# A new order for the first half of each pass: paired convolutions first, the norm beside the attention steps, queries and keys ahead of the turned output

**Profile.** One profiled execution on the slowest core, in us unless ns is written; L12 is line 12 of the kernel. 1 busy time (PEld: TensorE's weight loads), 2 busy tenths in 40 slices (PEclk: granted clock), 3 DMA queues, 4 the chain that ended last, 5 costly groups with the idle time before them and its releaser, 6 DMA issues.

```text
span 1333.0 us, 23281 instructions
## 1 busy us (share of the span) xinstructions
PE 1158.4 (87%) x7552; PEld 883.5 (66%) x7553; DVE 716.5 (54%) x1762; ACT 440.1 (33%) x931; POOL 389.7 (29%) x428
## 2 busy tenths in 40 slices
PE   3878999899989998998999899989977899999930
PEld 2546677677767776776677677767756677777720
DVE  3425744764475357445644753474445366666647
ACT  0413323332433232323323322433232344444432
POOL 1402413140224023231503140232215433334334
PEclk8869999899989998998999899989987899999975
DMA  7001000000000010000000000000033133333347
GB/s 278 1 0 33 9 25 16 31 32 0 16 31 32 0 37 11 32 16 31 24 8 16 31 32 0 16 0 32 16 127 130 41 91 109 105 111 106 110 144 245
DMA packets 38908, 70.82 MB, mean 53 GB/s; under 512 B 6173, under 2 KB 28512, under 8 KB 36960
## 3 DMA queue, kind: packets, MB, share of 16 engines
q1 hardware_dynamic: 27456, 46.19, 10.7%
q0 software_dynamic: 6672, 17.45, 3.5%
q10 hardware_dynamic: 4752, 6.82, 1.4%
HBM read 44.00 MB, written 27.48 MB: 54 GB/s over the span
## 4 chain that ended last, share of the span: by engine, by line
PE 69%; DVE 13%; issue 7%; ACT 7%; POOL 3%; DMA 0%; DVEq 0%; ACTq 0%; POOLq 0%
PE ps L708 20%; PE ps L866 7%; PE ps L804 5%; PE ps L857 5%; PE ps L787 5%; PE ps L819 4%; PE ps L858 4%; PE ps L859 4%; PE ps L1027 4%; PE ps L778 2%; PE ps L1004 2%; PE ps L1006 2%; PE ps L1005 2%; DVE scores L1121 2%; DVE mx L1119 2%
## 5 line engine op out<-in xcount | busy, mean ns | idle before, releaser
L1148 DVE SCALAR_TENSOR_TENSOR gate<-gate,ps 128x512 f32<-128x512 f32 x64 | 44.0, 688 | 182.2 <-ACT gate L570 182.2
L396 POOL TENSOR_TENSOR vare<-mv,epsv 128x4 f32<-128x4 f32 x24 | 4.8, 199 | 441.6 <-DVE mv L1100 441.6
L531 ACT ACTIVATE pT<-ps 128x512 f32<-128x512 f32 x128 | 76.5, 597 | 166.5 <-PE ps L804 166.5
L708 PE MATMUL ps<-nT,attnw 128*128 128x512 f32 x256 | 119.9, 618 | 7.0 <-ACT nT L536 7.0
L866 PE MATMUL ps<-w,hidT 128*128 128x256 f32 x512 | 124.0, 385 | 0.4 <-DVE hidT L1152 0.4
L1119 DVE TENSOR_REDUCE mx<-ps 128x16 f32<-128x1024 f32 x64 | 78.3, 1223 | 73.7 <-PE ps L787 73.7
L857 PE MATMUL ps<-hdT,w 128*128 128x512 f32 x256 | 109.8, 429 | 7.0 <-DVE hdT_low L1349 4.1
L415 POOL TENSOR_TENSOR kM<-kT,colv 128x512 f32<-128x512 f32 x64 | 65.9, 1040 | 157.8 <-DVE kT L1139 75.7
L804 PE MATMUL ps<-ident,probs 128*128 128x128 f32 x512 | 83.1, 286 | 30.3 <-ACT pT L531 12.4
L524 ACT ACTIVATE probs<-scores 128x1024 f32<-128x1024 f32 x64 | 67.7, 1057 | 120.0 <-DVE scores L1121 120.0
L866 PEld LDWEIGHTS ps<-w,hidT 128*128 128x128 f32 x512 | 94.2, 190 | 14.4 <-DVE hidT L1152 0.8
(11 more groups left out here) (153 smaller groups left out, 2279.8 us busy)
## 6 DMA issues: line engine op xcount, KB each, us to landing
m<-sent SPq DMA_DIRECT2D x72, 130.0 KB, 2.1
xT<-in_x SPq DMA_DIRECT2D x32, 256.0 KB, 4.2
zg<-back SPq DMA_DIRECT2D x8, 1024.0 KB, 6.4
wu_whole<-in_ew SPq DMA_DIRECT2D x1, 4096.0 KB, 14.3
my<-y_mid SPq DMA_DIRECT2D x32, 128.0 KB, 2.4
out<-my ACTq DMA_DIRECT2D x16, 252.0 KB
y_mid<-y SPq DMA_DIRECT2D x7, 512.0 KB, 2.9
attnw<-in_attn_w ACTq DMA_DIRECT2D x1, 2048.0 KB, 11.2
```

Of the source, the lines that this page charges most:

```text
L531: act.activation(pT[:, c, :], ps[:, 2, :], ACT.Copy).then_inc(s_pT_a, 1)
L708: mm = pe.matmul(dst, left(c), right(c), start=(c == 0), stop=(c == chunks - 1))
```

**Starting point.**

| | before |
|---|---|
| time, median of 3 runs | 1334.62 us |
| profiled execution, its own time | 1334.96 us |
| its span | 1333.0 us |
| PE (TensorE) busy | 1158.4 us, 87% |
| DVE (VectorE) busy | 716.5 us, 54% |
| ACT (ScalarE) busy | 440.1 us, 33% |
| POOL (GpSimd) busy | 389.7 us, 29% |
| mean granted TensorE clock | 0.932 |

**Task.**

```python
# token front end
xb = pad(x).reshape(B, 63, 2, 256)
h = einsum('btki,oik->bto', xb, conv_w) + conv_b + xb.mean(axis=2)
h = layernorm(h) * ln_gamma + ln_beta
# attention A: 16 heads of 16, causal, with biases
n = layernorm(h)
q, k, v = n @ Wq.T + bq, n @ Wk.T + bk, n @ Wv.T + bv
h = h + merge(softmax(causal(q @ k.T / 4)) @ v) @ Wo.T + bo
# attention B, dense feed-forward and experts, all on one normalised input
x = layernorm(h)
hd = x + rmsnorm(merge(softmax(causal(xq @ xk.T / 4)) @ xv) @ wo) * attn_norm_w
dense = hd + rmsnorm((silu(hd @ w1) * (hd @ w3)) @ w2) * ff_norm_w
sparse = rmsnorm(sum over the top 2 of 8 experts) * moe_norm_w
out = h + dense + sparse
```

**Change tried.** On TensorE the four convolutions of the next group become two pairs, each pair in one bank, and stand around the first score of attention B in place of between its steps. Normalisation, queries and keys of attention A come right after the steps, ahead of the transposes and the projection of attention B's output; the values come behind that projection. The scores of attention B use two pairs of banks in turn (0 and 4), so a score is issued two steps ahead. The first norm leaves VectorE: ScalarE applies mean and deviation, and GpSimd gamma and beta; its second statistics and normalisation are placed between the attention steps. The mask is added to the scores by a product of 64 rows for each of the two banks, with the mask as weights and a widened identity as moving data, where it was a product of 128 rows with the identity as weights.

```diff
--- before.py
+++ after.py
@@ -114,9 +115,9 @@
         colv = s1("colv", [P, 6 + RR])
         qscale = s1("qscale", [P, 2])
         qbias = s1("qbias", [P, C, 2])
-        identr = s1("identr", [P, P], F32R)
-        maskr = s1("maskr", [P, C * R, SLOT], F32R)
-        mask = s1("mask", [P, SLOT])
+        identr = s1("identr", [P, C * R, SLOT], F32R)
+        maskr = s1("maskr", [P, P], F32R)
+        mask = s1("mask", [P, P])
         lower = s1("lower", [P, E * E])
         h = s1("h", [P, T, D])
         rt = s1("rt", [P, T, D])
 ...
@@ -276,7 +278,10 @@
             return isinstance(g, int) and g == (G - 1 if a else 0)
         def score_bank(a, g, j):
-            return 6 if alone(a, g) and j % 2 else 0
+            if j % 2 == 0:
+                return 0
+            return 4 if a else 6 if alone(a, g) else 0
         def real(t):
             return not isinstance(t, int) or 0 <= t < NT
 ...
@@ -396,6 +402,19 @@
                 pool.tensor_tensor(vare[:], mv[:, :, 1], epsv[:], ALU.add).then_inc(s_vare, 1)
                 pool.wait_ge(s_vare, g * 3 + k + 1)
                 pool.tensor_tensor(rstd[:], vare[:], nhalf[:], ALU.pow).then_inc(s_rstd, 1)
+                if k == 0:
+                    pool.wait_ge(s_rstd, g * 3 + k + 1)
+                    pool.tensor_tensor(shifted[:], mv[:, :, 0], rstd[:], ALU.mult).then_inc(s_shifted, 1)
+                    pool.wait_ge(s_shifted, g * 2 + 1)
+                    pool.tensor_tensor(shifted[:], zeros[:], shifted[:], ALU.subtract).then_inc(s_shifted, 1)
+            def gamma_beta(g):
+                rows = [rowv[:, r:r + 1, :].broadcast_to([P, T, D]) for r in (GAMMA, BETA)]
+                pool.wait_ge(s_xhat, g * T + T)
+                pool.tensor_tensor(h0[:], h0[:], rows[0], ALU.mult).then_inc(s_gamma, 1)
+                pool.wait_ge(s_gamma, g + 1)
+                pool.tensor_tensor(h0[:], h0[:], rows[1], ALU.add).then_inc(s_beta, 1)
             def rms_power(g, k):
 ...
@@ -428,21 +447,23 @@
             def half(ga, gb):
                 if gb is not None:
-                    mask_keys(1, gb, 0)
-                    mask_keys(1, gb, 1)
+                    for j in range(3):
+                        mask_keys(1, gb, j)
+                if ga is not None:
+                    power(ga, 0)
+                if gb is not None:
+                    mask_keys(1, gb, 3)
+                if ga is not None:
+                    gamma_beta(ga)
+                    power(ga, 1)
+                if gb is not None:
                     pool.wait_ge(s_yst, PRIME + gb * 16)
                     pool.tensor_tensor(y[:], h[:], n[1][:], ALU.add).then_inc(s_y0, 1)
-                if gb is not None:
-                    mask_keys(1, gb, 2)
-                    mask_keys(1, gb, 3)
-                if ga is not None:
-                    power(ga, 0)
-                    power(ga, 1)
-                if gb is not None:
-                    rms_power(gb, 0)
                 if ga is not None:
                     mask_keys(0, ga, 0)
                     mask_keys(0, ga, 1)
+                if gb is not None:
+                    rms_power(gb, 0)
                 if gb is not None:
                     pool.wait_ge(s_y0, gb + 1)
                     pool.wait_ge(s_rt, PRIME + gb * 2 + 1)
 ...
@@ -562,6 +583,12 @@
                     act.activation(oT[:, :, 2 * P * b:2 * P * (b + 1)].rearrange("p e (t q) -> p t e q", q=SLOT),
                                    ps[:, b, :].rearrange("p (t e q) -> p t e q", e=2, q=SLOT), ACT.Copy).then_inc(s_oT_a, 1)
+            def normalise(g):
+                act.wait_ge(s_shifted, g * 2 + 2)
+                for j in range(T):
+                    act.activation(h0[:, j, :], h0[:, j, :], ACT.Identity, scale=rstd[:, j:j + 1], bias=shifted[:, j:j + 1])                       .then_inc(s_xhat, 1)
             def gates(g, i):
 ...
@@ -589,17 +616,21 @@
                 if Bh:
                     exps(1, gb, 0)
                     evac_v(gb)
+                if A:
+                    normalise(ga)
+                if Bh:
                     for j in range(T):
                         evac(1, gb, j)
                         if j + 1 < T:
                             exps(1, gb, j + 1)
-                    evac_o(1, gb)
-                    squares(gb, 0)
                 if A:
                     evac_n(0, ga)
                     if not Bh:
                         act.wait_ge(s_setup, 7)
                     evac_q(0, ga)
+                if Bh:
+                    evac_o(1, gb)
+                    squares(gb, 0)
                 if A and not Bh:
                     act.wait_ge(s_w[3], 80)
 ...
@@ -714,22 +745,26 @@
                         mm = pe.transpose(ps[:, bank + c, P * j:P * j + P], src[:, j, P * c:P * c + P], ident[:])
                     mm.then_inc(done, 1)
-            def conv(g, j):
+            def conv(g, two):
                 if isinstance(g, int):
                     pe.wait_ge(s_fold, 1)
-                elif j == 0:
-                    pe.wait_ge(s_k, g * 4)
-                    pe.wait_ge(s_lgs, g)
-                elif j == 2:
+                elif two == 0:
                     pe.wait_ge(s_rt, PRIME + (g - 1) * 2)
-                pe.wait_ge(s_x[j], g * 16 + 16)
-                project(ps[:, 4 + j, 0:D], lambda c: xT[:, j, c, :], lambda c: convw[:, c, :], XC).then_inc(s_conv, 1)
-            def turn_n(a, g):
+                for j in (2 * two, 2 * two + 1):
+                    pe.wait_ge(s_x[j], g * 16 + 16)
+                    mm = project(ps[:, 6 + two, D * (j % 2):D * (j % 2) + D], lambda c: xT[:, j, c, :],
+                                 lambda c: convw[:, c, :], XC)
+                mm.then_inc(s_conv, 1)
+            def turn_n(a, g, gb=None):
                 pe.wait_ge(s_n, g * (2 * T) + T * (a + 1))
                 if a:
                     pe.wait_ge(s_oT_a, g * 4 + 2)
+                elif gb is not None:
+                    pe.wait_ge(s_s_sub, gb * 8 + 8)
                 turn(n[a], 0, s_nT_ps)
             def queries(a, g):
 ...
@@ -765,17 +800,20 @@
                         past(pe, s_placed, g)
                     else:
                         pe.wait_ge(s_q, g * 4 + 4)
-                elif not alone(a, g):
+                elif not a and not alone(a, g):
                     pe.wait_ge(s_s_sub, g * 8 + k)
                 elif j >= 2:
                     pe.wait_ge(s_s_sub, g * 8 + k - 1)
                 elif a:
-                    pe.wait_ge(s_rt, PRIME + g * 2)
+                    pe.wait_ge(s_k, g * 4 + 4)
+                    pe.wait_ge(s_lgs, g + 1)
                 else:
                     pe.wait_ge(s_v0, g * 4 + 4)
                 bank = score_bank(a, g, j)
                 for u in range(U):
-                    pe.matmul(ps[:, bank + u, :], identr[:], maskr[:], start=True, stop=False, skip_group_check=True)
+                    rows = slice(P // U * u, P // U * (u + 1))
+                    pe.matmul(ps[:, bank + u, :], maskr[rows, :], identr[rows, :, :], start=True, stop=False,
+                              skip_group_check=True)
                 pe.wait_ge(s_km, g * 8 + k + 1)
                 if j == 0 and a == 0:
                     pe.wait_ge(s_q, g * 4 + 2)
 ...
@@ -891,24 +929,26 @@
             def half(ga, gb):
                 A, Bh = ga is not None, gb is not None
+                if A:
+                    conv(ga, 0)
                 if Bh:
                     score(1, gb, 0)
+                if A:
+                    conv(ga, 1)
+                if Bh:
                     values(1, gb)
-                if not A:
                     score(1, gb, 1)
-                if A:
-                    conv(ga, 0)
-                for j in range(T):
-                    if Bh:
+                    for j in range(T):
                         turn_p(1, gb, j, 0)
-                        ahead = j + 1 if A else j + 2
-                        if ahead < T:
-                            score(1, gb, ahead)
+                        if j + 2 < T:
+                            score(1, gb, j + 2)
                         turn_p(1, gb, j, 1)
                         weigh(1, gb, j, 0)
                         weigh(1, gb, j, 1)
-                    if A and j + 1 < T:
-                        conv(ga, j + 1)
+                if A:
+                    turn_n(0, ga, gb)
+                    queries(0, ga)
+                    keys(0, ga)
                 if Bh:
                     turn_o(1, gb)
 ...
@@ -918,13 +958,9 @@
                 if Bh:
                     project_o(1, gb)
                 if A:
-                    turn_n(0, ga)
-                    queries(0, ga)
+                    values(0, ga)
                 if A and Bh:
                     place_rows(gb)
-                if A:
-                    keys(0, ga)
-                    values(0, ga)
                 if Bh:
                     pe.wait_ge(s_hd, gb + 1)
                     if A:
```

(97 more changed lines are left out.)

**Estimate beforehand.** TensorE was taken to bound the kernel. From 1334.6 us, idle time added 10, clock saved 14 and mask products saved 13, giving 1318; it said 1316 us as the estimates leaned cautious, 8 times in 10 between 1286 and 1345.

**After the run.** Slower: a run takes 3.4% more time than it did.

The changed kernel takes 1379.2 us, the median of 4 runs (1378.09 to 1380.49); the ratio to the kernel before is 1.0335, 95% interval 1.0323 to 1.0348. That is slower, where 1316 us in a range of 1286 to 1345 us was forecast. The profiled execution has a span of 1378.1 us and a mean granted clock of 0.904 (0.932 before).

The account below looks back on a forecast made before the run.

Parts of the forecast that it names:

- this stretch: First half of each merged pass, second score step to query projection: TensorE bounds it; idle 1.8 of 22.0 and 2.85 of 14.0 us.
- the idle time and the clock loss: TensorE's two losses in the first half of each merged pass: 8 to 9 us per pass, about 60 us in all.
- idle time grow by about 1.5 us per pass: TensorE in the seven merged passes: waits in thinner attention steps and for hd add 10 us in all.
- a wait of about 4 us in the attention steps: TensorE waits there for VectorE, as steps without convolutions hold only about 4 us of TensorE work.
- 1 to 2 us more for hd: Estimated further TensorE wait per pass, since hd's chain now hides only under values and placement.
- half of the clock loss: First half of each merged pass: half of the clock loss of about 4 us goes, 14 us saved in all.
- 0.2 us to each of 64 pairs of mask products: Half-height mask matmuls on separate row groups: if they overlap, each 0.71 us pair loses about 0.2 us, 13 us in all.
- Its way to the slower side: Thin steps lower the clock through queries and keys, mask pairs don't overlap: +2 us per pass, 1349 us; slower overall 0.17.

**Why the prediction was wrong.**

The main cause of the loss is a collision of VectorE with GpSimd. On TensorE the new order makes the keys of attention A early, so GpSimd finishes masking them early, and its two additions of 1024 elements come right when VectorE works towards hdT_low, the part of the transposed hd that the feed-forward's first product waits for. Two small operations of the routing on VectorE, the picks, both inputs in SBUF, stand ahead of hdT_low. They went from 0.28 to 4.35 us, and TensorE's wait for hdT_low from 0.39 to 5.75 us in each of seven merged passes. The first part of a pass, from the router's products to the feed-forward's first product, went from 57.6 to 63.7 us in the mean. With nothing changed but GpSimd's additions waiting until hdT_low is written, the changed kernel fell from 1379.2 to 1329.9 us; with the picks, their sum and its cast moved behind hdT_low it took 1336.7 us. The first removes the whole loss, the second all but 0.2%.

The prediction, step by step:

- It held that TensorE bounds this stretch, and that a new order can win the idle time and the clock loss there, 8 to 9 us per pass. The stretch was read right, but that it can be won was not. With the collision gone TensorE idles 7.68 us in the first part of a pass, against 6.03 us before in the mean of the seven.
- It let idle time grow by about 1.5 us per pass, 10 us in all. **This is the step that failed.** The term counted a wait of about 4 us in the attention steps, thinner without the convolutions, and 1 to 2 us more for hd. Both were near: 4.0 us and 0.79 us were measured, and without the collision idle time grew by 1.65 us per pass in the mean. But the sum had no term for the wait behind hd, that for hdT_low, and so left it at its old 0.39 us; it measured 5.75 us, and idle time grew by 5.80 us per pass. Nothing in the sum let an operation on VectorE become longer by what GpSimd does beside it, and the picks' 0.28 us came from a moment when GpSimd stood idle. That GpSimd gets two operations more was noted, without a price, and the two that collided were not these but two old ones, moved in time by the earlier keys.
- It let half of the clock loss go, 14 us. None went. The granted clock of the first part was 0.91 to 0.94 before, 0.86 to 0.89 in the changed kernel and 0.89 to 0.94 with the collision removed. In this last case TensorE's work in that part took 50.6 us in the mean, as it did with the new mask products alone in the old order (50.5), so the order won no clock. The stall made the clock worse: in the second part, at 1.00 before, it was 0.98, since behind the 5.75 us of idle time the feed-forward's first products ran at a granted clock of 0.50 for about 3 us (mostly 0.63 us each instead of 0.40).
- It gave 0.2 us to each of 64 pairs of mask products, 13 us. The size was too small and its worth too large. From the start of the pair to the score products the trace has 0.64 us before and 0.34 us after. The Trainium skill, "TensorEngine Tiling (Array Packing)", section "Theoretical Speedup", gives up to twice the rate where the contraction is at most 64; the two spacings agree with near that. Added alone to the kernel before, the new products gave 6.5 us and not the 19 of 64 times 0.30: in the first part TensorE then waits for VectorE's norm, or runs at a lower clock.
- Its way to the slower side was that thin steps draw the clock down over queries and keys, which ends at 1349 us, above the 1345 of its own range. The side was right and the mechanism not the main one. Between the steps TensorE waited 4.0 us in one pass (for transposed and plain probabilities), where it had waited 3.8 us. With the turned output and its projection put back ahead, and so no collision, but the thin steps kept, the kernel took 1340.4 us: 0.4% over the kernel before, and not 3.4%. That the mechanism costs something is true: beside the new mask products alone, these steps cost 1.3 us per pass of busy time at a lower clock.

So the new order has little worth: with its defect removed the kernel is at 0.9969 of the kernel before (interval 0.9949 to 0.9989), and the new mask products alone, without the new order, at 0.9948 (0.9931 to 0.9964). The 1329.9 us lie inside the range that was forecast, but not by its sum: the 14 us of clock didn't come, and half of the 13 us of the mask products did.

**What to carry to other kernels.**

When an order changes on one engine, redo the timeline of the side engines, and look where a long GpSimd operation now meets VectorE operations whose inputs both lie in SBUF, or a cast; their lengths in the old profile hold only for the old neighbours. In a profile, compare the mean of each operation with itself: here a tiny operation that grew fifteenfold and ended together with a GpSimd operation was a blocked one, and it counted as busy. The cure was cheap: hold the operation that isn't urgent, or move the small ones behind what TensorE waits for.

**What the hardware showed that was not expected.**

- Two GpSimd additions, one straight after the other, held up two picks in turn. The first addition ended at 548.57 us and the next began at 548.52, the two picks had started at 546.56, and they were done only at 550.91. A single pick took 0.18 us before; in the changed kernel (duration in ns: least, median, most):

```profile
L1273 DVE SCALAR_TENSOR_TENSOR pick<-rank,place x16: 182/2060/2374, 157.4 to 1045.9; 128x32 f32<-128x32 f32 x16
```

- The delay goes both ways, to whoever came second: GpSimd's addition took 3.40 us when it started 0.05 us behind VectorE's addition of hd, and 2.37 us without.
- The stall of 5.75 us cost more than its length. With the wait down to 1.17 us a pass gained 6.2 us in the mean, of which 2.5 us were busy time on the same work at a higher granted clock. Of these, 1.15 us in the second part stand in every pass. The rest is less certain: the clock of the first part also varies without such a stall, from 0.91 to 1.00 between passes of the kernel with the mask products alone.
